# A two-layer cross-attention and feed-forward kernel: a shorter prologue, work moved into the first units, and layer norms of another make

## The chip, the cores and the metric

The kernel runs on one core of a Trainium2 chip. Its engines are TensorE (PE, the matrix products), VectorE (DVE), ScalarE (ACT), GpSimd (POOL) and SyncE (SP, which here only issues transfers); each runs a program of its own, and semaphores order them against each other. The metric is the device time of one launch in microseconds (us), as the median of several runs.

## The reference

The input is x, 2048 tokens of 128 numbers, and a context of 2048 rows of 96. Two layers follow each other, all in fp32:

```python
x = x + xattn0(layernorm(x), ctx)   # 8 heads of 128, every query against all 2048 context rows, output bias bout
x = x + moe(layernorm(x))           # 16 experts, top 4 out of 2 of 4 groups, and a shared expert
x = x + xattn1(layernorm(x), ctx)   # 16 heads of 8, inside batches of 64 tokens, then a relu MLP
x = x + ternary_ffn(layernorm(x))   # ternary weights 512 x 128 and back, gelu, rms norms
```

A layer norm takes mean and variance of each token over its 128 numbers, (x - mean) / sqrt(var + 1e-5), without weights.

## The kernel before

**Tiles.** Tokens lie on partitions, 16 tiles (TT) of 128, in NC = 4 chunks of W = 512 tokens with TC = 4 tiles each. A product of fp32 precision is three matmuls (`mm3`, L1092 to L1094) of operands that are split into a high and a low part.

**First attention.** For each head the query and key weights are folded into one 128 x 96 matrix (A_h, all eight in A_hi and A_lo, the one in use in Acur), and value and output weights into another (B_h, all in Bh). A *unit* is one head and one chunk of queries: 32 units. A unit has 8 *slots* (PAIRS), each for a pair of key blocks. In slot s PE makes the scores of pair s + 2 and the values product of pair s, and in slots 0 to 5 (3, 3, 3, 3, 3, 1 of them, `MX_SLOTS`) the first-pass scores of the next unit (`max_scores`, L1125), whose maxima the softmax needs. Those go through two PSUM banks: DVE reduces each (`max_block`, L827), and PE waits for the reduction before it writes that bank again. ACT takes the exponentials (`exps`), the low part of the probabilities (`p_low`) comes from POOL for pairs 0 and 1 of a unit (L426) and from DVE for the others (L842). At the end of a unit DVE adds the head's part to x (`add_head`, L852). Each engine's loop over heads 0 to 6 is a hardware loop (`Fori`); the last head is written out.

**Prologue.** All of this comes before unit 0: the A products of eight heads; the layer norm of all four chunks (DVE: `ln_centre`, `ln_sums`, `ln_scale`, `ln_low`; ACT: `ln_square`, `ln_root`, `ln_high`; PE: `ln_turn`, the transposes at L1099); the projections of chunks 0 and 1 (`project`); the splits of the context; the 16 first max blocks, with a B product (L1169) after every second one; constants and masks on POOL (L349 to L386), the sums and thresholds of the ternary weights on DVE; and the output bias, which ACT loads as a broadcast (L505) and POOL adds to x (L404). The transfers of x are issued by ACT, those of the weights and of the transposed context (ctxT) by SP.

**Later layer norms.** They have the numbers k = 2 (after the first attention, partly inside its last head), 3 (after the experts) and 4 (after the second attention, where `rms_scale` also folds in the rms norm of the ternary layer). Each has a square root on ACT for all 16 tiles at once and a table load for it. After the attention POOL sets the arrays pick, coef_split and V (L448 to L453), and ACT fills V before it takes the high parts of the turned tokens. At the end `tern_rms` (ACT, square root) and `tern_add` (DVE) scale the result and add it to x.

Of the kernel before, what the change touches and what calls it, by code (L numbers as in the profile page):

```python
# [5 lines left out]
P = 128  # L6
# [7 lines left out]
def two_layer_xattn_ffn(nc: bass.Bass, t, out):  # L14
# [39 lines left out]
    with stack:  # L54
# [11 lines left out]
        def sems(prefix, names):  # L66
# [21 lines left out]
        stage = sb("weight_stage", [P, FT * P])  # L88
        gate = sb("gate", [P, 2 * E], F32R)
# [52 lines left out]
        sel_a = sbp("sel_hi_rows", [P, FT - 1, P])  # L142
        sel_b = sbp("sel_lo_rows", [P, FT - 1, P])
# [55 lines left out]
        def unit_rows(t):  # L199
# [5 lines left out]
        ld_bout, ld_ctx, ld_w0, ld_b0, ld_l1, ld_stage = sems("loaded", "bout ctx qk0 vo0 l1 stage")  # L205
# [3 lines left out]
        ctx_hi_done, ctx_lo_done, A_done, A_hi_done, A_lo_done, B_zero, B_done, B_copied = sems(  # L209
            "pro", "ctx_hi ctx_lo A A_hi A_lo B_zeroed B B_copied")  # L210
        abs_done, alpha_done, thr_done, tern_done, w_split, masks_done, x_biased = sems(
            "weights", "abs alpha thr ternary split masks x_biased")
        ln_c, ln_sq, ln_var, ln_std, ln_n, ln_T, ln_hi, ln_lo = sems(
            "ln", "centred squared var std normed transposed hi lo")
# [17 lines left out]
        rms_root = sem("rms_root")  # L232
# [11 lines left out]
        CREDIT = 2  # L244

# [38 lines left out]

        def bank4(b):

            return ps[:, b, :].rearrange("p (a d) -> p a d", a=TC)
# [15 lines left out]
        A_BANK = 4  # L303
# [5 lines left out]


        @block.sync
        def _(sp):
            sp.dma_start(wq0[:], t["wq0"]).then_inc(ld_w0, 16)
            sp.dma_start(wk0[:], t["wk0"]).then_inc(ld_w0, 16)
            sp.dma_start(ctxT[0:C, :], t["ctxT"]).then_inc(ld_ctx, 16)
# [19 lines left out]
        C_REST = 6  # L335
        LD_W0, LD_CTX, LD_B0, LD_L1 = 2 * 16, 2 * 16, 2 * 16, 9 * 16
# [3 lines left out]
        def _(pool):  # L340
            links = [0]

            def link(ins):
# [5 lines left out]
            pool.memset(ctx_k[:, :, C:C + 1], 1.0).then_inc(c_ones, 1)  # L349
            pool.wait_ge(c_ones, 1)  # L350
            pool.memset(ctxT[C:C + TC, :], 1.0).then_inc(c_ones, 1)
            pool.wait_ge(c_ones, 2)
            pool.memset(f32(q_lo[C:C + TC, :, :]), 0.0).then_inc(c_rest, 1)
            pool.wait_ge(c_rest, 1)
# [11 lines left out]
            link(pool.memset(Bh[:], 0.0))  # L366
            pool.memset(Bh[C:C + 1, :, D:D + 1], 1.0).then_inc(B_zero, 1)
            pool.wait_ge(B_zero, 1)
            pool.memset(half_mean[:], 0.5 / (P * FF)).then_inc(c_rest, 1)
            pool.memset(ones_col[:], 1.0).then_inc(c_rest, 1)  # L370

            link(pool.memset(mask16[:], 1.0))
            link(pool.affine_select(out=mask16[:], in_=mask16[:], compare_op=ALU.is_ge, fill=0.0, base=0,
                                    pattern=[[-HD, H1]], channel_multiplier=1))
            pool.affine_select(out=mask16[:], in_=mask16[:], compare_op=ALU.is_ge, fill=0.0, base=HD - 1,
                               pattern=[[HD, H1]], channel_multiplier=-1).then_inc(c_rest, 1)
            link(pool.memset(earlier[:], 1.0))
            pool.affine_select(out=earlier[:], in_=earlier[:], compare_op=ALU.is_gt, fill=0.0, base=0,
                               pattern=[[1, 4], [-1, 4]], channel_multiplier=0).then_inc(c_rest, 1)

            for s, base in ((sel_a, 0), (sel_b, -2 * E)):
                link(pool.memset(s[:], 1.0))
                v = s[:].rearrange("e t (h f) -> e t h f", h=2)
                link(pool.affine_select(out=v, in_=v, compare_op=ALU.is_equal, fill=0.0, base=base,
                                        pattern=[[-2, FT - 1], [-1, 2], [0, P // 2]], channel_multiplier=1))
            pool.tensor_tensor(sel[:], sel_a[:], sel_b[:], ALU.add).then_inc(c_rest, 1)  # L386

            def current_head(h, after):

                if after is not None:  # L390
                    pool.wait_ge(proj_done, after)
# [4 lines left out]
            pool.wait_ge(A_lo_done, 1)  # L396
            current_head(0, None)
            pool.wait_ge(ctx_hi_done, 1)
            pool.tensor_tensor(ctxT_lo[:], ctxT[:], f32(ctxT_hi[:]), ALU.subtract).then_inc(ctx_lo_done, 1)
            pool.wait_ge(ctx_hi_done, 2)  # L400
            pool.tensor_tensor(ctx_lo[:], ctx_k[:], f32(ctx_hi[:]), ALU.subtract).then_inc(ctx_lo_done, 1)
            pool.wait_ge(ln_c, NC)
            pool.wait_ge(ld_bout, 16)
            pool.tensor_tensor(x[:], x[:], bout[:].unsqueeze(1).broadcast_to([P, TT, D]), ALU.add).then_inc(x_biased, 1)  # L404
# [24 lines left out]
            def pool_body(h, weights=None, last=False):  # L429
# [11 lines left out]
            pool_body(0, weights=[split_some((0,)), split_some((1,)), split_some((2,)), split_some((3,))])  # L441
# [5 lines left out]
            pool.wait_ge(mx_read, NMX + NI * MXI - NMX)  # L447
# [17 lines left out]

            pool.wait_ge(masks_done, 1)
# [10 lines left out]
            o1_low(NC - 1)  # L477


        @block.scalar  # L480
        def _(act):
# [3 lines left out]
            def ln_square(k, n):  # L485
                act.wait_ge(ln_c, NC * (k - 1) + n + 1)
                nc.scalar.activation(tiles(sq, n), tiles(xc, n), ACT.Square).then_inc(ln_sq, 1)

# [4 lines left out]
            def ln_root(k):  # L493
                act.wait_ge(ln_var, NC * k)
                nc.scalar.activation(row_std[:], row_var[:], ACT.Sqrt, bias=eps_ln[:], scale=1.0 / D).then_inc(ln_std, 1)

            def ln_high(k):
                for n in range(NC):
                    act.wait_ge(ln_T, NC * (k - 1) + n + 1)
                    copy(chunk(xT_hi, n), ps[:, LN_BANK[k] + n, :]).then_inc(ln_hi, 1)  # L500
# [1038 lines left out]
```

## Time and profile before

| | us |
|---|---|
| median of 3 runs (lowest, highest) | 1234.53 (1231.95, 1235.24) |
| the profiled execution: its time, its span | 1233.42, 1231.6 |
| prologue, to the first values product | 55.15 |
| first attention, to the last addition to x | 954.39 |
| experts, to the first transpose of layer norm 3 | 1082.48 |
| second attention, to the last scaled tokens of layer norm 4 | 1197.49 |

The mean granted TensorE clock of the profiled execution is 0.971 of full speed. The span is the time from the first to the last instruction; the difference to the execution's time, 1.8 us, lies around it.

### The profile page before, as it was taken

To read this page: it belongs to the slowest core of one execution; us is meant where nothing else is said; L and a number is where in the kernel's file an instruction comes from. 1 tells how busy PE (TensorE), PEld (TensorE's weight loads), DVE (VectorE), ACT (ScalarE), POOL (GpSimd) and SP (SyncE) were. 2 spreads that over 40 slices of the span, in tenths; PEclk is the share of its full clock that TensorE was granted. 3 is DMA by queue.
4 is the path that set the end of the run, shared out by engine and by line. 5 is a ranking of instruction groups with operands and counts; after the bars stand their busy time and mean duration, and the time that the engine had idled before them with its cause. 6 is when DMAs were issued, how large, how long until landed. Compare 5 with 4: busy or idle time off the path is not lost.

```text
span 1231.6 us, 16057 instructions
## 1 busy us (share of the span) xinstructions
PE 1137.3 (92%) x5354; PEld 852.6 (69%) x5354; DVE 890.3 (72%) x1396; ACT 697.2 (57%) x860; POOL 268.1 (22%) x169
## 2 busy tenths in 40 slices
PE   2899999999999999999999999999998799877857
PEld 2577777777777777777777777777776677645546
DVE  6677777776667777777666677777774678878868
ACT  2455555555665555555566555555566454455656
POOL 6422221321122111111112211111111100065500
PEclk9899999999999999999999999999999899968979
DMA  6000000000000000000000000000000000000001
GB/s 167 20 20 20 3 9 0 0 0 0 0 0 0 0 0 0 0 0 0 0 0 0 0 0 0 0 0 1 1 1 1 1 1 1 1 1 1 1 0 35
DMA packets 9108, 8.72 MB, mean 7 GB/s; under 512 B 3026, under 2 KB 7828, under 8 KB 8980
## 3 DMA queue, kind: packets, MB, share of 16 engines
q1 hardware_dynamic: 4756, 6.40, 1.7%
q10 hardware_dynamic: 4320, 1.90, 0.6%
q8 instruction: 19, 0.31, 0.1%
q14 instruction: 13, 0.11, 0.0%
HBM read 7.25 MB, written 1.05 MB: 7 GB/s over the span
## 4 chain that ended last, share of the span: by engine, by line
PE 80%; DVE 11%; ACT 3%; issue 3%; DMA 1%; POOL 1%; DVEq 0%; ACTq 0%
PE ps L1092 21%; PE ps L1094 21%; PE ps L1093 21%; PE ps L1125 10%; PE ps L1247 2%; DVE max_part L827 2%; DVE gmax L1001 1%; PE ps L1099 1%; DVE gsum L1008 1%; DMA x_tok<-in_x_dram 1%; DVE act_lo L969 1%; DVE x_centred L786 1%; PE ps L1131 1%; DVE row_sum L770 1%; PE ps L1460 1%
## 5 line engine op out<-in xcount | busy, mean ns | idle before, releaser
L530 ACT ACTIVATE p_hi<-ps 128x1024 fp32r<-128x1024 f32 x256 | 263.0, 1027 | 361.4 <-PE ps L1094 361.4
L827 DVE TENSOR_REDUCE max_part<-ps 128x1 f32<-128x512 f32 x512 | 336.6, 684 | 80.3 <-PE ps L1125 80.0
L426 POOL TENSOR_TENSOR p_lo<-p_full,p_hi 128x1024 fp32r<-128x1024 f32 x64 | 152.0, 2396 | 709.3 <-ACT p_full L536 709.3
L536 ACT ACTIVATE p_full<-ps 128x1024 f32<-128x1024 f32 x256 | 261.0, 1019 | 0.0
L842 DVE TENSOR_TENSOR p_lo<-p_full,p_hi 128x1024 fp32r<-128x1024 f32 x192 | 241.3, 1257 | 8.8 <-ACT p_full L536 7.8
L1125 PE MATMUL ps<-ctxT_hi,q_hi 96*128 96x512 f32 x512 | 204.6, 410 | 6.5 <-DVE max_part L827 5.4
L1092 PE MATMUL ps<-q_hi,ctxT_hi 100*128 100x512 f32 x512 | 205.7, 402 | 0.5 <-DVE threshold L872 0.5
L1092 PE MATMUL ps<-p_hi,ctx_hi 128*97 128x512 f32 x512 | 204.1, 399 | 1.4 <-POOL p_lo L426 0.8
L1094 PE MATMUL ps<-q_hi,ctxT_lo 100*128 100x512 f32 x512 | 203.1, 397 | 0.0
L1093 PE MATMUL ps<-q_lo,ctxT_hi 100*128 100x512 f32 x512 | 202.3, 395 | 0.0
L1094 PE MATMUL ps<-p_hi,ctx_lo 128*97 128x512 f32 x512 | 201.8, 394 | 0.0
L1093 PE MATMUL ps<-p_lo,ctx_hi 128*97 128x512 f32 x512 | 201.1, 393 | 0.0
L1125 PEld LDWEIGHTS ps<-ctxT_hi,q_hi 96*128 96x128 f32 x512 | 97.2, 190 | 48.8 <-DVE max_part L827 23.7
L848 DVE RECIPROCAL recip_den<-ps 128x4 f32<-128x4 f32 x32 | 5.9, 184 | 167.3 <-PE ps L1247 167.3
L1092 PEld LDWEIGHTS ps<-q_hi,ctxT_hi 100*128 100x128 f32 x512 | 97.4, 190 | 23.5 <-ACT p_full L536 0.6
L1093 PEld LDWEIGHTS ps<-q_lo,ctxT_hi 100*128 100x128 f32 x512 | 97.6, 191 | 22.1
L1094 PEld LDWEIGHTS ps<-q_hi,ctxT_lo 100*128 100x128 f32 x512 | 96.5, 189 | 22.5
L1092 PEld LDWEIGHTS ps<-p_hi,ctx_hi 128*97 128x97 f32 x512 | 83.6, 163 | 40.5 <-DVE p_lo L842 10.1
L1094 PEld LDWEIGHTS ps<-p_hi,ctx_lo 128*97 128x97 f32 x512 | 82.7, 162 | 35.5
L1093 PEld LDWEIGHTS ps<-p_lo,ctx_hi 128*97 128x97 f32 x512 | 83.9, 164 | 31.1
L969 DVE TENSOR_TENSOR act_lo<-act_full,act_hi 128x512 fp32r<-128x512 f32 x60 | 42.1, 703 | 8.0 <-ACT act_hi L483 7.4
L458 POOL TENSOR_SCALAR kT<-act_full,mask_pair 128x512 f32<-128x512 f32 x12 | 20.2, 1686 | 122.6 <-ACT act_full L483 122.6
(244 smaller groups left out, 1259.0 us busy)
## 6 DMA issues: line engine op xcount, KB each, us to landing
weight_stage<-in_w_dram SPq DMA_DIRECT2D x3, 576.0 KB, 3.4
x_tok<-in_x_dram ACTq DMA_DIRECT2D x4, 256.0 KB, 12.6
out_dram<-x_tok SPq DMA_DIRECT2D x4, 256.0 KB, 2.3
ctxT<-in_ctxT_dram SPq DMA_DIRECT2D x1, 768.0 KB, 8.8
ctx_k<-in_ctx_dram ACTq DMA_DIRECT2D x1, 768.0 KB, 10.6
wq0T<-in_wq_dram SPq DMA_DIRECT2D x1, 512.0 KB, 4.1
wo<-in_wo_dram SPq DMA_DIRECT2D x1, 512.0 KB, 10.2
wk0T<-in_wk_dram SPq DMA_DIRECT2D x1, 384.0 KB, 5.8
```

The lines of the kernel that those rows point to most:

```text
L426: pool.tensor_tensor(p_lo[:, j % 4, :], p_f[:, j % 2, :], f32(p_hi[:, j % 4, :]), ALU.subtract).then_inc(pl_pool_done, 1)
L458: pool.tensor_scalar(batches(kT1, n)[:, :, j, :], act_f[:, n].rearrange("p (b m) -> p b m", m=M), mask_pair[:, j:j + 1], None, ALU.mult).t ...
L530: nc.scalar.activation(p_hi[:, j % 4, :], src, ACT.Exp, scale=SCORE0).then_inc(ph_done, 1)
L536: nc.scalar.activation(p_f[:, j % 2, :], src, ACT.Exp, scale=SCORE0).then_inc(pf_done, 1)
L827: nc.vector.reduce_max(mx_part[:, k // NC, k % NC:k % NC + 1], ps[:, max_bank(k, first), :], axis=AX).then_inc(mx_read, 1)
L842: nc.vector.tensor_tensor(p_lo[:, j % 4, :], p_f[:, j % 2, :], f32(p_hi[:, j % 4, :]), ALU.subtract).then_inc(pl_done, 1)
L969: nc.vector.tensor_tensor(act_lo[:, u % 4, :], act_f[:, u % 4, :], f32(act_hi[:, u % 4, :]), ALU.subtract).then_inc(lo_done, 1)
L1092: mm(o, l_hi, r_hi, start=start, stop=False)
L1093: mm(o, l_hi, r_lo, start=False, stop=False)
L1094: return mm(o, l_lo, r_hi, start=False, stop=stop)
L1125: mm(ps[:, max_bank(k, first), :], q_hi[0:C, i % 2, qt * P:(qt + 1) * P], ctxT_hi[0:C, kc * W:(kc + 1) * W], start=True, stop=True).then_i ...
L1247: last = mm(y_tiles[:, k, 0:D + 1], o_sb[:, k * P:(k + 1) * P], b_h, start=True, stop=True)
```

## The change

- The prologue makes only A of head 0, the layer norm and projection of chunks 0 and 1 and the first maxima. The A products of the other heads stand between the first eight max blocks, the B products behind blocks 10 to 13.
- Head 0 is taken out of the hardware loop. Its units 0 and 1 hold the layer norm of chunks 2 and 3 (statistics in slot 2, scaling and transposes in slot 3, low parts in slot 4), unit 2 the sums and thresholds of the ternary weights, unit 3 the head masks. POOL makes the later constants in unit 0.
- SP holds the transfer of ctxT, and all behind it, until chunk 1 of x has landed. The bias goes into a row of Bh that the products of a unit read anyway; its broadcast and its addition are gone.
- Every layer norm takes mean and variance from BN_STATS and BN_AGGR on DVE and scales with one TENSOR_SCALAR per tile. The inverse root is a power on POOL (`inverse_root`), but for chunks 0 and 1 at the start, where ACT takes the root and DVE the reciprocal. ACT's squares and its table loads for roots are gone. Layer norms 2 to 4 are scaled chunk by chunk.
- At the end DVE reads the sums of squares (`tern_mean`) and POOL takes the root.

```diff
         def _(sp):
+            sp.wait_ge(ld_x[1], 16)
+            sp.dma_start(ctxT[0:C, :], t["ctxT"]).then_inc(ld_ctxT, 16)
...
+            sp.wait_ge(B_zero, 1)
+            sp.dma_start(Bh[C:C + 1, 0, 0:D], t["bout"]).then_inc(ld_bout, 16)
...
         def _(pool):
-            pool.tensor_tensor(x[:], x[:], bout[:].unsqueeze(1).broadcast_to([P, TT, D]), ALU.add).then_inc(x_biased, 1)
+            def inverse_root(k, n):
+                pool.wait_ge(ln_var, NC * (k - 1) + n + 1)
+                i = slice(n * TC, (n + 1) * TC)
+                pool.tensor_tensor(row_scale[:, i], row_var[:, i], powers[:, 0, :], ALU.pow).then_inc(ln_root, 1)
+                if k == 4:
+                    pool.tensor_tensor(row_rms[:, i], mean_var[:, i, 1], powers[:, 1, :], ALU.pow).then_inc(rms_root, 1)
...
+                    if first and qb < 2:
+                        inverse_root(1, qb + 2)
+                    if last and qb:
+                        inverse_root(2, qb - 1)
...
-            pool.wait_ge(mx_read, NMX + NI * MXI - NMX)
+            inverse_root(2, NC - 1)
             pool.memset(pick[:, :, E:E + 1], -1.0)
...
+            for n in range(NC):
+                inverse_root(4, n)
+            for n in range(NC):
+                pool.wait_ge(std_done, n + 1)
+                i = slice(n * TC, (n + 1) * TC)
+                pool.tensor_tensor(row_rms[:, i], row_std[:, i], powers[:, 1, :], ALU.pow).then_inc(rms_total, 1)
...
         def _(act):
-            act.dma_start(bout[:], t["bout"].broadcast_to([P, D])).then_inc(ld_bout, 16)
             act.dma_start(ctx_k[:, :, 0:C], t["ctx"].rearrange("(i p) c -> p i c", p=P)).then_inc(ld_ctx, 16)
...
+            for n in range(NC):
+                copy(chunk(ctxT_hi, n), chunk(ctxT, n)).then_inc(ctxT_hi_done, 1)
...
         def _(dve):
+            def ln_stats(k, n):
+                for j in range(TC):
+                    last = nc.vector.bn_stats(tile_stats[:, j, :], x[:, n * TC + j, :])
+                link(last)
+                for j in range(TC):
+                    last = nc.vector.bn_aggr(mean_var[:, n * TC + j, :], tile_stats[:, j, :])
+                link(last)
+                nc.vector.tensor_scalar(row_var[:, n * TC:(n + 1) * TC], mean_var[:, n * TC:(n + 1) * TC, 1], LN_EPS, None,
+                                        ALU.add).then_inc(ln_var, 1)
...
+                for j in range(n * TC, (n + 1) * TC):
+                    last = nc.vector.tensor_scalar(xc[:, j, :], x[:, j, :], mean_var[:, j, 0:1], row_scale[:, j:j + 1],
+                                                   ALU.subtract, ALU.mult)
+                last.then_inc(ln_n, 1)
...
         def _(pe):
+                        if first_head and s == LN_TURN and qb < 3:
+                            pe.wait_ge(ql_done, i + 2)
+                            if qb < 2:
+                                ln_turn(1, qb + 2)
+                            else:
+                                alpha()
                         if s == 5 and more:
+                            if first_head and qb < 2:
+                                pe.wait_ge(ln_lo, qb + 3)
```

Where instructions moved, by the order in which each engine issues them. First DVE in unit 0, slots 2 and 3, before (L827 is a max block, L842 the low part of a pair, REGISTER_ALU an address):

```order
L827 TENSOR_REDUCE max_part<-ps 128x1
L819 REGISTER_ALU
L820 TENSOR_TENSOR q_lo<-ps,q_hi 96x512
L824 REGISTER_ALU
L827 TENSOR_REDUCE max_part<-ps 128x1
L841 REGISTER_ALU
L842 TENSOR_TENSOR p_lo<-p_full,p_hi 128x1024
```

The same place of the changed kernel, where L847 is a max block and L862 the low part of a pair:

```order
L847 TENSOR_REDUCE max_part<-ps 128x1 x2
L840 TENSOR_TENSOR q_lo<-ps,q_hi 96x512
L789 BN_STATS tile_stats<-x_tok 128x6 x4
L792 BN_AGGR mean_var<-tile_stats 128x2 x4
L794 TENSOR_SCALAR row_var<-mean_var 128x4
L847 TENSOR_REDUCE max_part<-ps 128x1
L862 TENSOR_TENSOR p_lo<-p_full,p_hi 128x1024
L847 TENSOR_REDUCE max_part<-ps 128x1 x2
L808 TENSOR_SCALAR x_centred<-x_tok,mean_var,row_scale 128x128 x4
L847 TENSOR_REDUCE max_part<-ps 128x1
```

Nine instructions stand between q_lo and the first max block of slot 3, and four more behind slot 3's last one. Then PE in the prologue before, from its first product to the first B product (L1169):

```order
L1110 MATMUL ps<-wk0T,wq0T 128x96 x8
L1099 MATMUL ps<-ident,x_centred 128x128 x16
L1092 MATMUL ps<-xT_hi,A_current 96x512
L1093 MATMUL ps<-xT_lo,A_current 96x512
L1094 MATMUL ps<-xT_hi,A_current 96x512
L1125 MATMUL ps<-ctxT_hi,q_hi 128x512 x2
L1169 MATMUL ps<-wo,wv0T 96x128
```

And PE in the prologue of the changed kernel (L1158 and L1213 are A products, L1149 transposes, L1170 a first max block):

```order
L1158 MATMUL ps<-wk0T,wq0T 128x96
L1149 MATMUL ps<-ident,x_centred 128x128 x4
L1142 MATMUL ps<-xT_hi,A_current 96x512
L1143 MATMUL ps<-xT_lo,A_current 96x512
L1144 MATMUL ps<-xT_hi,A_current 96x512
L1149 MATMUL ps<-ident,x_centred 128x128 x4
L1170 MATMUL ps<-ctxT_hi,q_hi 128x512
L1213 MATMUL ps<-wk0T,wq0T 128x96
```

Of 16 transposes four stand ahead of the first projection now, four behind it, and eight are in units 0 and 1; one A product is left ahead of them. Last, POOL in unit 0 of the changed kernel, from the low parts of pairs 0 and 1 (L447) through the power (L423) to the gate's split (L431); before, the split followed the low parts at once:

```order
L447 TENSOR_TENSOR p_lo<-p_full,p_hi 128x1024 x2
L423 TENSOR_TENSOR row_scale<-row_var,powers 128x4
L402 MEMSET half_mean 128x128
...
L413 MEMSET spare 128x1024
L415 AFFINE_SELECT spare<-spare 128x1024
L413 MEMSET spare 128x1024
L415 AFFINE_SELECT spare<-spare 128x1024
L417 TENSOR_TENSOR sel<-spare 128x1024
L431 CAST gate<-weight_stage 128x16
```

All constants that stood in the prologue for later stages stand behind the power of chunk 2 now.

## Rows read from the trace of the kernel before

**Rows 1.** Windows, columns: stretch, length, busy us (count) per engine, PEclk, DMA.

```profile
46.50:51.30 4.80, 4.79 (x11) 3.64 (x12) 1.66 (x5) 2.12 (x3) 0.00 (x0) 0.50 0.00 0
...
55.00:83.00 28.00, 27.85 (x123) 21.05 (x124) 19.38 (x29) 16.44 (x18) 5.13 (x5) 1.00 0.06 22
```

**Rows 2.** Waits of PE, 55 to 930 us: instruction <- releaser: us in total, times, longest us.

```profile
PE ps L1125 <- DVE max_part L827: 5.4, 5, 1.6
```

**Rows 3.** DVE timeline, prologue; columns: start, us, instruction, operands, idle before.

```profile
5.69 0.69 DVE L770 TENSOR_REDUCE row_sum<-x_tok 128x4 f32<-128x512 f32 x1 [5.69 <-DMA x_tok<-in_x_dram]
...
14.07 1.85 DVE L771 TENSOR_SCALAR row_mean<-row_sum 128x4 f32<-128x4 f32 x1
...
23.13 6.87 DVE L786 TENSOR_TENSOR x_centred<-x_centred,row_scale 128x512 f32<-128x512 f32 x4
...
34.22 9.91 DVE L827 TENSOR_REDUCE max_part<-ps 128x1 f32<-128x512 f32 x16 [1.44 <-PE ps L1125]
```

**Rows 4.** PE timeline, first values product, layer norm 3, sums of the end.

```profile
55.15 0.47 PE L1092 MATMUL ps<-p_hi,ctx_hi 128*97 128x512 f32 x1 [0.34 <-POOL p_lo L426]
...
1082.48 3.57 PE L1099 MATMUL ps<-ident,x_centred 128*128 128x128 f32 x16 [1.74 <-DVE x_centred L786]
...
1223.53 1.02 PE L1460 MATMUL ps<-ones_col,hidden_sq_sum 128*128 128x1 f32 x8 [1.98 <-ACT row_std L744]
```

**Rows 5.** ACT timeline, prologue and the start of the second stage.

```profile
3.38 5.92 ACTq L505 DMA_DIRECT2D bout_bc<-in_bout_dram  x1
...
9.84 1.28 ACT L491 ACT_TABLE_LOAD   x1 [9.84 <-issue]
...
22.32 1.89 ACT L483 ACTIVATE ctxT_hi<-ctxT 100x2048 fp32r<-100x2048 f32 x1
...
959.95 3.15 ACT L483 ACTIVATE V<-ps 64x256 f32<-64x256 f32 x8 [1.03 <-POOL V L453]
```

**Rows 6.** DMA issues of the page: the transposed context, KB, us to landing.

```profile
ctxT<-in_ctxT_dram SPq DMA_DIRECT2D x1, 768.0 KB, 8.8
```

**Rows 7.** DVE timeline, units 0 and 1 of head 0.

```profile
65.59 0.68 DVE L827 TENSOR_REDUCE max_part<-ps 128x1 f32<-128x512 f32 x1
66.19 1.21 DVE L842 TENSOR_TENSOR p_lo<-p_full,p_hi 128x1024 fp32r<-128x1024 f32 x1
...
69.02 0.69 DVE L827 TENSOR_REDUCE max_part<-ps 128x1 f32<-128x512 f32 x1 [0.43 <-PE ps L1125]
...
82.29 1.13 DVE L852 SCALAR_TENSOR_TENSOR x_tok<-ps,recip_den,x_tok 128x128 f32<-128x128 f32 x4
...
87.22 3.14 DVE L842 TENSOR_TENSOR p_lo<-p_full,p_hi 128x1024 fp32r<-128x1024 f32 x1
```

**Rows 8.** POOL timeline, prologue, head 0, end of attention.

```profile
13.56 2.34 POOL L386 TENSOR_TENSOR sel<-sel_hi_rows,sel_lo_rows 128x1024 fp32r<-128x1024 f32 x1
...
52.72 4.73 POOL L426 TENSOR_TENSOR p_lo<-p_full,p_hi 128x1024 fp32r<-128x1024 f32 x2 [9.93 <-ACT p_full L536]
...
57.67 0.22 POOL L412 TENSOR_TENSOR gate<-weight_stage,gate 128x16 fp32r<-128x16 f32 x1
...
86.61 2.68 POOL L412 TENSOR_TENSOR expert_weights<-weight_stage,expert_weights 128x1152 fp32r<-128x1152 f32 x1
...
954.45 0.13 POOL L448 MEMSET pickable<- 128x16 f32 x1 [20.20 <-DVE x_tok L852]
```

**Rows 9.** DVE timeline after attention, places of layer norms 3, 4 and the end.

```profile
976.61 1.32 DVE L939 MAX8 top<-pickable 128x8 f32<-128x16 f32 x16
...
1077.35 0.69 DVE L975 TENSOR_TENSOR x_tok<-x_tok,ps 128x512 f32<-128x512 f32 x1 [2.41 <-PE ps L1099]
...
1176.54 0.68 DVE L975 TENSOR_TENSOR x_tok<-x_tok,ps 128x512 f32<-128x512 f32 x1
...
1194.99 2.50 DVE L786 TENSOR_TENSOR x_centred<-x_centred,row_scale 128x512 f32<-128x512 f32 x4
...
1223.41 0.17 DVE L1072 TENSOR_SCALAR row_rms<-row_std 128x12 f32<-128x12 f32 x1 [0.37 <-ACT row_std L744]
```

More of the change, by code:

```diff
@@ L365, in _ @@
                                pattern=[[-1, W]], channel_multiplier=P).then_inc(c_ident, 1)
[L366 to L386, printed above, removed]
             def current_head(h, after):
-                if after is not None:
-                    pool.wait_ge(proj_done, after)
+                pool.wait_ge(proj_done, after)
                 pool.tensor_copy(Acur[:, 0, :], A_hi[:, bass.ds(h, 1), :].rearrange("p a c -> p (a c)"))
@@ L427, in p_low, with pool_body @@
                                    ALU.subtract).then_inc(pl_pool_done, 1)
-            def pool_body(h, weights=None, last=False):
+            def pool_body(h, weights=None, first=False, last=False):
                 for qb in range(NC):
@@ L584, in _ @@
                 v_copy(r)
-            ln_high(2)
+            for n in range(NC):
+                ln_high(2, n)
             def silu(u):
@@ L633, in _ @@
             k1_out(1)
-            ln_high(3)
+            for n in range(NC):
+                ln_high(3, n)
             def q1_out(n):
@@ new lines, in rms_scale @@
+            def rms_scale(n):
+                i = slice(n * TC, (n + 1) * TC)
+                dve.wait_ge(rms_root, n + 1)
+                link(nc.vector.tensor_tensor(row_rms[:, i], row_scale[:, i], row_rms[:, i], ALU.mult))
+                link(nc.vector.tensor_scalar(row_rms[:, i], row_rms[:, i], RMS_EPS, None, ALU.add))
+                link(nc.vector.reciprocal(row_rms[:, i], row_rms[:, i]))
+                link(nc.vector.tensor_tensor(row_scale[:, i], row_scale[:, i], row_rms[:, i], ALU.mult))
@@ L854, in add_head @@
                 last.then_inc(mx_read, 1)
+            q_low(0, 0)
             for k in range(NMX):
@@ L900, in dve_body @@
                             add_head(qb, i)
-            with dve.Fori(0, H0 - 1) as h:
-                dve_body(h, False)
-            dve_body(H0 - 1, True)
+            dve_body(0, first=True)
+            with dve.Fori(1, H0 - 1) as h:
+                dve_body(h)
+            dve_body(H0 - 1, last=True)
             dve.wait_ge(mx_read, NI * MXI)
-            ln_centre(2, NC - 1)
-            ln_sums(2, NC - 1)
-            ln_scale(2)
-            ln_low(2)
+            ln_stats(2, NC - 1)
+            ln_scale(2, NC - 1)
+            for n in range(NC):
+                ln_low(2, n)
             dve.wait_ge(lg_done, 1)
@@ L1268, in _ @@
                 values_rows(r)
-            ln_turn(2)
+            for n in range(NC):
+                ln_turn(2, n)
             pe.wait_ge(w_split, 2 * len(to_split))
@@ L1341, in _ @@
                 mm(ps[:, n, :], wk1[:], chunk(ctxT[0:C + 1, :], n), start=True, stop=True).then_inc(kT_done, 1)
-            ln_turn(3)
+            for n in range(NC):
+                ln_turn(3, n)
             def project1(n):
@@ L1438, in _ @@
             mlp_back(3)
-            ln_turn(4)
+            for n in range(NC):
+                ln_turn(4, n)
             pe.wait_ge(tern_done, 2)
```

399 lines of the change are left out of this document (219 added, 180 removed).

## The prediction, made before the changed kernel ran

> **What bounds the kernel now.** I read the windows of busy time first. PE is busy for 27.85 of the 28.00 us of the first unit, at full granted clock [rows 1]. So a unit takes what PE takes, and whatever is put into one costs its PE time and each stall it causes. The waits confirm it for the other units: from 55 to 930 us PE lost 5.4 us to maxima that DVE had not yet reduced, in 5 waits of at most 1.6 us [rows 2]. Before 55.15 us PE makes no values product [rows 4]; there the reader is to follow the chain of single steps in the timelines. Between the stages (layer norms 2, 3 and 4) DVE is the engine that PE waits for.
>
> So the change exchanges a latency-bound prologue for work in units where PE has no time to give. Layer norms 2 to 4 and the end are separate terms.
>
> **Term 1, the prologue.** Before, DVE gets the first chunk at 5.69 us, starts the 16 first maxima at 34.22 [rows 3], and values begin at 55.15 [rows 4]: 20.93 us from maximum to values.
>
> The new chain to the first maximum has two arms. Arm one is chunk 0: statistics (priced under term 2 at 1.8) end at 7.5. The root waits for ACT, whose fifth DMA issue before lasted from 3.38 to 9.30 with the table load of 1.28 behind it [rows 5]. The fifth is now another transfer; ended with the fourth issue the root would be free at once, ended as before it starts at 10.6. I take the middle, an end near 8, and the root done at 9.8. Reciprocal and scaling .9, four transposes .9, high and low part 1.3, three products and the high part of q 2.7 bring it to about 15.6. Arm two is ctxT, which SP now issues when chunk 1 of x is there. Before, DVE had that chunk by 13.35, with 768 KB of ctxT on the way beside it; issue to landing of ctxT was 8.8 [rows 3, 6]. Without that load I take the chunk at 8.5, between 5.69 and 13.35, ctxT at 17.0, its first quarter split in 1.89 / 4 = .47 [rows 5], and a maximum at 18.0. Arm two ends last.
>
> From there to values I keep the 20.93 and change three things: the seven A products between the maxima and a clock that falls when PE waits for DVE's maxima (4.80 us at half clock stand at 46.50 [rows 1]) cost 1.0; q_low stands ahead of the maxima, -.6; the second projection stands behind the first scores, -1.3. That is 20.0, values at 38.0, and the term is 38.0 - 55.15 = **-17.1**. Bounds: with ctxT early, arm one sets the first maximum at 16.8 (-18.3); with the chunk no earlier than 13.35 it comes at 13.35 + 8.8 + 1.0 = 23.1 (-12.0).
>
> **Term 2, head 0.** None of BN_STATS, BN_AGGR and the scaling stands in the trace. For four BN_STATS of 128 x 128 the nearest row is four operations of that size in 1.13 us; the lower bound is one reduction of 512 columns, .68 [rows 7]. For four BN_AGGR, sixteen MAX8 over 16 columns take 1.32 [rows 9], so .33, and four small operations of .17 give .68; I take .5. With .17 for adding epsilon, statistics are 1.8 (1.2 to 2.0). Four scalings: .7 (to 1.13).
>
> The Trainium skill ("VectorE: DVE Perf Modes", the section on the TRN2 errata) says that an SBUF operand costs a fixed latency per instruction, which many small tiles pay each, and gives 58 cycles plus the columns at 0.96 GHz. An estimate from it is .19 us for 128 columns, .78 for four, so statistics of 1.4 and a sum .8 lower; the rule speaks against four tiles where one operation of 512 columns stood.
>
> In unit 0 the maxima of slots 3 and 4 start at 65.59 and 69.02, a slot of 3.43 in which DVE idles .43 [rows 7]. Statistics stand ahead of slot 3's first maximum, the scaling behind its last. DVE reaches the end of the scaling at 65.59 + 1.8 + 3.0 (three maxima at .6, one low part 1.2) + .7 = 71.1; PE would finish slot 3 some .9 before the next maximum, at 68.1, and its transposes queue there, with all scores behind them. That is a stall of 3.0, the waits for late maxima within it, plus .5 for transposes: 3.5 for each of units 0 and 1. The low part of the tokens (.69 in slot 4) lies in the .43 idle and in the slack of slots 6 and 7, where no maxima stand.
>
> Behind the power POOL runs its constants back to back. DVE and POOL disturb each other: a low part of 1.21 takes 3.14 beside POOL's 2.68, and a four-column operation of .17 takes 1.85 and ends at 15.92, with POOL's addition at 15.90 [rows 3, 7, 8]. I add 2.0 in unit 0, about one such wait (1.85); lower bound 0, upper bound 6.6, the sum of the two fills, two selections and the addition (2.34 [rows 8]; the others about 1 each).
>
> The Trainium skill ("SBUF — State Buffer", "Who interferes with whom") says that whichever of a GpSimd instruction and a contending VectorE instruction starts first holds the shared ports for its whole length. The 1.85 row agrees; the rule alone would add one such wait per POOL instruction met, which is rival 1.
>
> In unit 2 the sum of the ternary weights stands ahead of slot 3's maxima: 1024 columns, as a low part has, so 1.2 [rows 7], all of it late for PE. Unit 3, four small operations, .5. Together 7.0 + 2.0 + 1.2 + .5 = **+10.7** (5.5 to 16).
>
> **Term 3, the power on POOL.** The trace shows none. Bounds: .22 for a 128 x 16 operation, 2.37 for one of 128 x 1024 [rows 8]; with four columns I take .5, near the lower row. After attention, POOL's fills began at 954.45, right at the last addition to x, and ACT's filling of V waited for POOL's last fill [rows 5, 8]. Now the power stands ahead of them, and ahead of it statistics: 1.8 + .5 = **+2.3**. In the experts three statistics replace a sum, a mean and a subtraction (about .2 more each, DVE being needed at once): **+.6**.
>
> **Term 4, layer norm 3.** PE's sixteen transposes began at 1082.48 after 1.74 idle for DVE [rows 4]. Twelve can now start when PE is free, at 1080.74, since chunks 0 to 2 are scaled earlier: **-1.7**. The last four want addition (to 1078.04 [rows 9]) + 1.8 + power + .7 by 1083.4, so a power up to 2.9 is hidden.
>
> **Term 5, layer norm 4.** DVE takes from 1176.54 to 1197.49, 20.95 us [rows 9], with waits for ACT's squares inside. Now: four additions 2.8, four statistics 7.2, two other operations 1.3, four times scaling .7 and its four small operations .85 (.17 each and their gaps [rows 9]) 6.2, waits .4: 17.9, **-3.0**.
>
> **Term 6, the end.** DVE's mean of the last chunk stands ahead of the scaling of the other three, so that now waits for the last sums on PE (eight in 1.02 [rows 4]) and a small operation, against .37 idle before [rows 9]: with the handovers **+1.2**.
>
> **The sum** is -17.1 + 10.7 + 2.3 + .6 - 1.7 - 3.0 + 1.2 = -7.0, so 1226.4 against the execution's own 1233.42. That one lies 1.1 below the median of the runs; on the median's scale I predict **1227**. A change under 0.3%, 3.7 us, can't be told from none by measuring here.
>
> **Rivals.**
> 1. *The first units give nearly all back.* Each scaling and low part meets another POOL instruction, so 6.6 instead of 2.0 (+4.6); unit 1 meets the weight split (+1.5), and PE's clock falls after its two stalls: 2.4 us each if as long as the 4.80 at half clock [rows 1]. For it: DVE has .43 idle per slot. Against it: PE idles only 3 us at once. Time 1232 to 1238. Chance .23.
> 2. *Slower: the power is dear.* It stands ahead of POOL's fills once and twice per chunk in layer norm 4. A power of p us costs p - .5 in the first place and, past .75, about 2 (p - .75) in the second; in the units and layer norm 3 it is hidden to about 3. It eats the gain of 7 at p = 3.1, and 4 us give 1227 + 3.5 + 6.5 + 2 + 1 = 1240. For it: no row shows a power on POOL. Against it: 3.1 is more than 1024 columns of subtraction cost there. Chance .08.
> 3. *The slots absorb it.* Statistics at 1.2, no contention, stalls of 2 (term 2 at +6), the prologue at -18.3, .6 less in term 3 and 2 less in term 5: about 1218. Chance .13.
> 4. *The prologue stays bound by arrivals.* The chunk comes no earlier than before, and the prologue gives 12.0: 1232. Against it, less competes for the queues. Chance .10.
>
> **How the numbers follow.** The forecast's own range is 1221 to 1231, chance .46. The range reaches to rivals 1 and 3: 1217 to 1237. Faster by over 0.3% (below 1230.8): .45 from the forecast, .13 from rival 3, .04 from rival 4, in all .62. Slower (above 1238.2): .06 from rival 2, .02 from rival 1. The rest, .30, is within.
>
> **What will show it.** Term 1: the first values product near 38, the first maximum near 18, ctxT landing last. Term 2: two waits of PE of about 3 us for DVE's scaled tokens, in units 0 and 1; BN_STATS near .28 each; a scaling that ends with a POOL instruction would speak for rival 1, and a granted clock under 1 in a slice after a stall. Term 3: the length of POOL's power, and fills that start 2.3 after the last addition to x. Terms 4 to 6: no idle ahead of the transposes of layer norm 3, 17.9 us for DVE in layer norm 4, the scaling at the end behind the last sums. I am wrong if the first maximum comes after 21, if a unit loses more than 5 us, or if a power takes over 1.5.

## The result, and the profile after

The changed kernel took 1231.83 us in the median of 20 runs, the kernel before 1234.22 in as many; the ratio is 0.9984 (95% interval 0.9977 to 0.9990). One of the 20 executions of the kernel before, at 1615.98, lies far off the others and is not in the ratio; the median of the other 19 is 1233.93. So the change is 2 us faster. That is less than the 0.3% that I had called the limit of what can be told, though with 20 executions the interval does leave out 1, and it is under a third of the 7 that I had forecast. The profiled execution has a span of 1229.1 us against 1231.6.

Where the two traces stand against each other at eight places (start of the row named, us, but for the last two, which are ends):

| place | before | after | after minus before |
|---|---|---|---|
| first values product | 55.15 | 36.16 | -19.0 |
| unit 0, first addition to x | 82.29 | 70.70 | -11.6 |
| unit 1, first addition | 111.81 | 107.48 | -4.3 |
| last unit, first addition | 953.27 | 950.50 | -2.8 |
| first logits reduced | 970.01 | 971.47 | +1.5 |
| first product behind layer norm 3 | 1085.81 | 1085.69 | -0.1 |
| last scaled tokens of layer norm 4 | 1197.49 | 1194.25 | -3.2 |
| end of the span | 1231.6 | 1229.1 | -2.5 |

The prologue gave 19.0 us, and units 0 and 1 took 14.7 of them back. First PE's rows, timeline of the changed kernel: the first values product, which answers to the first of [rows 4], then two waits of unit 0 and one of unit 1.

```profile
36.16 0.44 PE L1142 MATMUL ps<-p_hi,ctx_hi 128*97 128x512 f32 x1
...
48.68 0.50 PE L1170 MATMUL ps<-ctxT_hi,q_hi 96*128 96x512 f32 x1 [0.59 <-DVE max_part L847]
...
53.80 1.09 PE L1149 MATMUL ps<-ident,x_centred 128*128 128x128 f32 x4 [3.93 <-DVE x_centred L808]
...
89.96 1.08 PE L1149 MATMUL ps<-ident,x_centred 128*128 128x128 f32 x4 [4.56 <-DVE x_centred L808]
```

PE stood still for 3.93 and 4.56 us ahead of the transposes, for tokens that DVE had still to scale. The waits of PE from 30 to 930 us put that beside all others ([rows 2] before):

```profile
PE ps L1149 <- DVE x_centred L808: 8.5, 2, 4.6
PE ps L1170 <- DVE max_part L847: 5.4, 7, 1.6
```

DVE's rows of the same stretch, to be read beside [rows 7]:

```profile
46.56 0.86 DVE L789 BATCH_NORM_STATS2 tile_stats<-x_tok 128x6 f32<-128x128 f32 x4
47.45 0.38 DVE L792 BATCH_NORM_AGGREGATE mean_var<-tile_stats 128x2 f32<-128x6 f32 x4
...
50.87 2.78 DVE L808 TENSOR_SCALAR x_centred<-x_tok,mean_var,row_scale 128x128 f32<-128x128 f32 x4
...
70.70 1.13 DVE L872 SCALAR_TENSOR_TENSOR x_tok<-ps,recip_den,x_tok 128x128 f32<-128x128 f32 x4
...
86.39 3.42 DVE L808 TENSOR_SCALAR x_centred<-x_tok,mean_var,row_scale 128x128 f32<-128x128 f32 x4
```

And POOL's, where the power stands that no row of before showed, and the constants behind it ([rows 8] before):

```profile
48.11 1.03 POOL L423 TENSOR_TENSOR row_scale<-row_var,powers 128x4 f32<-128x4 f32 x1 [8.76 <-DVE row_var L794]
...
50.37 0.95 POOL L413 MEMSET spare<- 128x1024 f32 x1
...
54.90 2.37 POOL L417 TENSOR_TENSOR sel<-spare 128x1024 fp32r<-128x1024 f32 x1
...
953.24 1.01 POOL L423 TENSOR_TENSOR row_scale<-row_var,powers 128x4 f32<-128x4 f32 x1 [15.24 <-DVE row_var L794]
...
956.12 3.66 POOL L482 MEMSET V<- 128x4096 f32 x1
```

The statistics cost what I had thought or less (1.4 us with the epsilon, forecast 1.8), the power 1.0 instead of .5. The scaling is the surprise: 2.78 and 3.42 beside POOL's work, where an undisturbed one takes 1.11. The windows show what PE's clock did ([rows 1] have the columns):

```profile
48.00:54.54 6.54, 2.03 (x9) 1.36 (x9) 5.66 (x9) 1.14 (x2) 6.01 (x12) 0.75 0.00 0
54.54:58.10 3.56, 3.56 (x10) 2.74 (x9) 1.47 (x2) 0.78 (x2) 3.40 (x4) 0.50 0.00 0
90.50:95.50 5.00, 5.00 (x14) 3.82 (x13) 2.42 (x3) 2.03 (x3) 0.00 (x0) 0.50 0.25 98
966.00:972.00 6.00, 6.00 (x28) 5.90 (x28) 0.63 (x2) 0.00 (x0) 0.00 (x0) 0.50 0.00 0
```

After each of the two waits PE works at half clock, 1.2 GHz, for 4 to 5 us, and again behind the attention. There DVE and ACT show the following ([rows 5, 8] before); the rows are the last addition's unit, the scaling of the last chunk, the logits, and ACT's high parts:

```profile
950.50 1.13 DVE L872 SCALAR_TENSOR_TENSOR x_tok<-ps,recip_den,x_tok 128x128 f32<-128x128 f32 x4
...
954.28 5.64 DVE L808 TENSOR_SCALAR x_centred<-x_tok,mean_var,row_scale 128x128 f32<-128x128 f32 x4 [1.12 <-POOL row_scale L423]
...
971.47 0.69 DVE L956 TENSOR_REDUCE logit<-ps 128x256 f32<-128x512 f32 x1 [5.37 <-PE ps L1352]
```

```profile
962.99 2.07 ACT L520 ACTIVATE xT_hi<-ps 128x512 fp32r<-128x512 f32 x4
```

The scaling of 1.1 us takes 5.64 and ends at 959.92; POOL's fill of V ends at 956.12 + 3.66 = 959.78. Only then does ACT fill V, and only behind that take the high parts, at 962.99. From the last unit's first addition to the logits it is 20.97 us, before 16.74. From here on the terms are small: layer norm 3's transposes lose their idle of 1.74 ([rows 4] before), layer norm 4 takes 17.6 us on DVE (1176.68 to 1194.25, before 20.95), and at the end DVE waits 1.30 for the last sums:

```profile
1083.17 1.48 PE L1149 MATMUL ps<-ident,x_centred 128*128 128x128 f32 x12
...
1085.00 0.66 PE L1149 MATMUL ps<-ident,x_centred 128*128 128x128 f32 x4 [0.36 <-DVE x_centred L808]
```

```profile
1176.68 0.68 DVE L1016 TENSOR_TENSOR x_tok<-x_tok,ps 128x512 f32<-128x512 f32 x1
...
1193.13 1.12 DVE L808 TENSOR_SCALAR x_centred<-x_tok,mean_var,row_scale 128x128 f32<-128x128 f32 x4
...
1221.17 0.16 DVE L1107 TENSOR_SCALAR row_std<-ps 128x4 f32<-128x4 f32 x1 [1.30 <-PE ps L1535]
```

### The profile page after: what moved, and what is told of

It is laid out like the page before. It is cut to its first block, busy times and chain, and to the rows that moved or that the text cites. A ratio compares the mean times of both kernels' runs of the same rounds, so it can differ in the third digit from the quotient of the medians.

```text
span 1229.1 us, 15948 instructions
## 1 busy us (share of the span) xinstructions
PE 1138.3 (93%) x5356; PEld 852.0 (69%) x5356; DVE 884.2 (72%) x1537; ACT 681.7 (55%) x838; POOL 289.9 (24%) x192
## 4 chain that ended last, share of the span: by engine, by line
PE 80%; DVE 13%; ACT 2%; issue 2%; DMA 1%; POOL 1%; ACTq 0%; DVEq 0%
PE ps L1142 21%; PE ps L1144 21%; PE ps L1143 21%; PE ps L1170 9%; PE ps L1318 2%; DVE max_part L847 2%; DVE p_lo L862 2%; DVE gmax L1042 1%; DVE x_centred L808 1%; DVE gsum L1049 1%; PE ps L1149 1%; DVE tile_stats L789 1%; PE ps L1374 1%; DMA ctxT<-in_ctxT_dram 1%; PE ps L1176 1%
## 5 line engine op out<-in xcount | busy, mean ns | idle before, releaser
L847 DVE TENSOR_REDUCE max_part<-ps 128x1 f32<-128x512 f32 x512 | 337.1, 684 | 91.7 <-PE ps L1170 91.3
L447 POOL TENSOR_TENSOR p_lo<-p_full,p_hi 128x1024 fp32r<-128x1024 f32 x64 | 152.1, 2397 | 665.6 <-ACT p_full L565 665.6
L862 DVE TENSOR_TENSOR p_lo<-p_full,p_hi 128x1024 fp32r<-128x1024 f32 x192 | 239.4, 1247 | 8.5 <-ACT p_full L565 7.4
L1170 PE MATMUL ps<-ctxT_hi,q_hi 96*128 96x512 f32 x512 | 206.2, 412 | 6.6 <-DVE max_part L847 5.4
L1170 PEld LDWEIGHTS ps<-ctxT_hi,q_hi 96*128 96x128 f32 x512 | 97.7, 191 | 48.8 <-DVE max_part L847 24.0
L423 POOL TENSOR_TENSOR row_scale<-row_var,powers 128x4 f32<-128x4 f32 x14 | 14.7, 1052 | 187.2 <-DVE row_var L794 187.2
```

The source lines that it names most:

```text
L423: pool.tensor_tensor(row_scale[:, i], row_var[:, i], powers[:, 0, :], ALU.pow).then_inc(ln_root, 1)
L447: pool.tensor_tensor(p_lo[:, j % 4, :], p_f[:, j % 2, :], f32(p_hi[:, j % 4, :]), ALU.subtract).then_inc(pl_pool_done, 1)
L847: nc.vector.reduce_max(mx_part[:, k // NC, k % NC:k % NC + 1], ps[:, max_bank(k, first), :], axis=AX).then_inc(mx_read, 1)
L862: nc.vector.tensor_tensor(p_lo[:, j % 4, :], p_f[:, j % 2, :], f32(p_hi[:, j % 4, :]), ALU.subtract).then_inc(pl_done, 1)
L1170: mm(ps[:, max_bank(k, first), :], q_hi[0:C, i % 2, qt * P:(qt + 1) * P], ctxT_hi[0:C, kc * W:(kc + 1) * W], start=True, stop=True).then_i ...
```

## The experiments

Ten kernels, each timed in rounds with the kernel before. All but one are the changed kernel with an edit. Ratios are to the kernel before; the changed kernel's own is 0.9984, so a ratio of 0.9949 is .35%, or 4.3 us, better than that.

| run | median, us | ratio (95% interval) |
|---|---|---|
| e1_quiet_pool | 1227.25 | 0.9949 (0.9937, 0.9962) |
| e1_busy_wait | 1230.00 | 0.9970 (0.9959, 0.9982) |
| e2_quiet_busy | 1228.12 | 0.9953 (0.9939, 0.9967) |
| e1_ln_early | 1220.45 | 0.9894 (0.9879, 0.9908) |
| e2_ln_early2 | 1219.34 | 0.9883 (0.9867, 0.9900) |
| e1_v_first | 1225.42 | 0.9934 (0.9920, 0.9948) |
| e3_fills_order | 1229.78 | 0.9967 (0.9956, 0.9978) |
| e3_before_v | 1235.80 | 1.0023 (1.0014, 1.0033) |
| e2_early2_v | 1213.68 | 0.9838 (0.9824, 0.9851) |
| e2_early2_v_tail | 1211.64 | 0.9831 (0.9813, 0.9848) |

For the first five, the traces give the length of units 0 and 1: unit 0 from the first values product to its first addition to x, unit 1 from there to its own. Before, they are 82.29 - 55.15 = 27.14 and 29.52 us; the table has what each kernel takes above that.

| kernel | unit 0 | unit 1 | both |
|---|---|---|---|
| changed | +7.4 | +7.3 | +14.7 |
| e1_quiet_pool | +5.8 | +3.9 | +9.6 |
| e1_busy_wait | +6.6 | +6.2 | +12.8 |
| e2_quiet_busy | +5.7 | +3.8 | +9.5 |
| e1_ln_early | +3.7 | +0.5 | +4.3 |
| e2_ln_early2 | +0.9 | +0.5 | +1.5 |

**Does POOL make the scaling long?** e1_quiet_pool.

```diff
                     if first and qb < 2:
                         inverse_root(1, qb + 2)
+                        pool.wait_ge(ln_n, qb + 3)
```

> The changed kernel, but POOL starts its constants (unit 0) and its weight split (unit 1) only once DVE has scaled the chunk. Theory: of the 14.7 us that units 0 and 1 lose in the changed kernel, 4.0 come from DVE's scaling meeting POOL (2.78 and 3.42 us instead of 1.10). Then the scalings take 1.1 each, PE's two waits for the scaled tokens fall from 8.5 in all to about 4.5, and the time to 1228; if the shorter waits also leave PE's clock up, to 1224. Rival: what DVE has to do in its full slots sets the loss, and the constants only meet the low parts one slot later: 1231 to 1232, the waits hardly shorter.

Measured: 4.3 us better than the changed kernel. DVE's two scalings and PE's waits in its trace:

```profile
51.50 1.11 DVE L809 TENSOR_SCALAR x_centred<-x_tok,mean_var,row_scale 128x128 f32<-128x128 f32 x4
...
85.34 1.11 DVE L809 TENSOR_SCALAR x_centred<-x_tok,mean_var,row_scale 128x128 f32<-128x128 f32 x4
```

```profile
PE ps L1150 <- DVE x_centred L809: 4.5, 2, 2.3
```

The scalings are 1.11, the waits 4.5 in all, as the theory had it. The meeting with POOL is shown as the cause of 5.0 us in the two units (14.7 - 9.6, unrounded), 4.0 of them in the scalings themselves.

**What does the fallen clock cost?** e1_busy_wait, and then the same with POOL quiet, e2_quiet_busy (7 products instead of 12).

```diff
                             if qb < 2:
+                                for _ in range(12):
+                                    mm(ps[:, Q_BANK, :], q_hi[0:C, i % 2, 0:P], ctxT_hi[0:C, 0:W], start=True, stop=True)
                                 ln_turn(1, qb + 2)
```

> The changed kernel with 12 idle products (128 x 512, about 0.23 us each, into the bank that the transposes then overwrite) on PE ahead of the transposes in units 0 and 1. Theory: behind each wait PE's clock is at half for 3.6 and 4.8 us because PE stood still, which costs 1.8 and 2.1 us. With 2.8 us of work inside waits of 3.9 and 4.6 the clock stays up: 1228. Rival: the clock does not depend on this wait, or the products delay the transposes: 1232 or more.

> Both of two edits: POOL starts constants and weight split only behind DVE's scaling, and PE does 7 idle products (1.6 us) inside the two waits that are left, 2.3 us each. Theory: what is left of the clock's cost there, about 1.8 us per unit, goes, since PE stands still for well under 1 us: 1227.3 - 3.6 = 1223.7, the granted clock at 1.00 behind both transposes. Rival: the clock falls after any such wait, or its fall costs little: 1227.

In e1_busy_wait 1.04 us of the first wait are left and 1.73 of the second:

```profile
54.53 0.66 PE L1149 MATMUL ps<-ident,x_centred 128*128 128x128 f32 x4 [1.04 <-DVE x_centred L808]
...
89.91 0.66 PE L1149 MATMUL ps<-ident,x_centred 128*128 128x128 f32 x4 [1.73 <-DVE x_centred L808]
```

Windows of PE's work behind them:

```profile
54.50:58.10 3.60, 3.57 (x18) 2.88 (x19) 1.94 (x2) 1.84 (x3) 3.52 (x3) 1.00 0.00 0
91.00:95.00 4.00, 4.00 (x13) 2.87 (x12) 2.48 (x4) 2.13 (x3) 0.00 (x0) 0.57 0.19 75
```

Behind the first the clock stays at full, where the changed kernel had .50 in nearly the same stretch; behind the second it falls, though later (after 91 us, in the changed kernel before 89). So with PE kept at work the clock does stay up in the first unit. But the time gained is 1.7 us (0.9970 against 0.9984, whose intervals overlap; 1.9 in the two units), not the 3.8 of the theory, and 1.1 of the 1.9 lie in unit 1, where the clock still fell. In e2_quiet_busy both waits are down to .5 and the clock is 1.00 behind both, and nothing at all is won over e1_quiet_pool (0.9953 and 0.9949; the units +9.5 and +9.6). Its waits tell why:

```profile
PE ps L1171 <- DVE max_part L848: 6.1, 8, 1.6
PE ps L1143 <- DVE p_lo L863: 2.6, 4, 1.4
PE ps L1150 <- DVE x_centred L809: 1.1, 2, 0.5
```

PE, faster now, waits for low parts and maxima (8.7 us, 6.4 in e1_quiet_pool) for which DVE is late. DVE is later by about as much because its low parts now stand beside POOL's constants and weight split, which both kernels have only put off. Two of its rows, a low part of unit 0 and one of unit 1:

```profile
59.04 2.23 DVE L863 TENSOR_TENSOR p_lo<-p_full,p_hi 128x1024 fp32r<-128x1024 f32 x1
...
88.17 2.75 DVE L863 TENSOR_TENSOR p_lo<-p_full,p_hi 128x1024 fp32r<-128x1024 f32 x1
```

In e1_quiet_pool these two took 1.65 and 1.83; a third, 2.13 here, took 1.22 there. So my theory, that the half clock costs half its length, did not hold in these two kernels: what PE gained by the clock it lost in waits for DVE. What the half clock would cost with POOL's work out of these units was not tried.

**Is it DVE's work in the full slots?** e1_ln_early takes statistics, powers and scaling of chunks 2 and 3 out of the units.

```diff
             max_rows(0, 0)
+            for n in (2, 3):
+                dve.wait_ge(ld_x[n], 16)
+                ln_stats(1, n)
+            ln_scale(1, 2)
+            ln_scale(1, 3)
...
-                                    ln_stats(1, qb + 2)
...
-                                ln_scale(1, qb + 2)
```

> The changed kernel, but statistics, power and scaling of chunks 2 and 3 stand behind the first max row in the prologue, where DVE is idle for 7.8 us while PE makes the first scores; transposes, high and low parts stay in units 0 and 1. Theory: the loss of units 0 and 1 is DVE's lateness, POOL's disturbance of it and the clock that follows; all go, PE pays the transposes alone, and 12 us come back: 1220, with no wait for scaled tokens. Rival: what sits in the units disturbs in other ways (constants on POOL, low parts of the tokens, the clock), and 5 us or less come back: 1227; or the values begin later by what was put ahead of them: 1232.

Measured: 1220.45, 11 us better than the changed kernel. Unit 1 is back to +.5, unit 0 to +3.7; what it keeps is one more meeting, rows of DVE and of POOL:

```profile
33.44 6.67 DVE L808 TENSOR_SCALAR x_centred<-x_tok,mean_var,row_scale 128x128 f32<-128x128 f32 x8
```

```profile
34.63 4.85 POOL L449 TENSOR_TENSOR p_lo<-p_full,p_hi 128x1024 fp32r<-128x1024 f32 x2
```

e2_ln_early2 puts the two statistics ahead of the first maxima and the powers ahead of POOL's context split, the scalings staying where they are.

```diff
             q_low(0, 0)
+            for n in (2, 3):
+                dve.wait_ge(ld_x[n], 16)
+                ln_stats(1, n)
             for k in range(NMX):
```

> The early layer norms again, but statistics of chunks 2 and 3 stand ahead of the first maxima (DVE idles 2.4 us there), the powers ahead of POOL's context split, and the scalings alone behind the first max row. In the run before, scaling ended only at 40.1 because it met POOL's low parts (8 scalings in 6.67 us), and PE lost 1.6 us for a late maximum. Theory: scaling ends before POOL's first low part, 2 to 3 us less: 1218. Rival: the first maxima come later by the statistics put ahead of them, and the sum is zero: 1220.5.

Measured: 0.9883 against 0.9894, within each other's intervals. The trace shows the step itself, unit 0 at +.9, but not as the theory had it:

```profile
30.65 6.28 DVE L808 TENSOR_SCALAR x_centred<-x_tok,mean_var,row_scale 128x128 f32<-128x128 f32 x8
```

The eight scalings still met POOL, now in its splits of context and A as well as a low part. They ended at 36.9 instead of 40.1 because they began 2.8 us earlier. Of the 2.8 us that the two units gave, this execution lost 1.1 in unit 2 and .9 behind the attention, which the edit does not touch. In sum the units' loss falls into three parts: 5.0 us go when POOL stays away from the scaling; 8.2 more go when statistics, power and scaling leave the units (9.6 to 1.5, unrounded), and with them the fall of the clock and the last meetings of low parts with POOL; 1.5 are left for transposes, high and low parts.

**What is lost behind the attention?** e1_v_first lets POOL fill V first, take the power, and fill the rest once the chunk is scaled; e3_fills_order only puts the fills of before back ahead of the power; e3_before_v changes the order of the fills in the kernel before.

```diff
-            inverse_root(2, NC - 1)
+            pool.wait_ge(mx_read, NI * MXI)
+            pool.memset(V1[:], 0.0).then_inc(v_zero, 1)
+            inverse_root(2, NC - 1)
+            pool.wait_ge(ln_n, 2 * NC)
             pool.memset(pick[:, :, E:E + 1], -1.0)
...
-            pool.memset(V1[:], 0.0).then_inc(v_zero, 1)
```

> The changed kernel, but after attention POOL fills V first, then takes the power, and fills the other arrays once the last chunk is scaled. Theory: the changed kernel loses 2.6 us here because POOL's fills wait for statistics and power, and 1.6 more up to the logits because PE's clock is low. The high parts of the tokens begin near 958.6 instead of 963.0 and the time falls to 1227.5 or, if the clock recovers too, 1226. Rival: the last scaling and its transposes set this stage, not the fills: at most 1 us, 1231.

> The changed kernel with only the place of the power undone: after attention POOL makes its fills in the order of before, and the power of the last chunk behind them. Theory: the fills start 2.5 us earlier, the scaling meets none of them (1.1 instead of 5.6 us) though it waits for the power, and the high parts start at 960.5 instead of 963.0: 1229.3, or 1228 if PE's clock recovers as well. Rival: the power behind the fills is as late as the fills behind the power: 1231.8.

> The kernel before, with one edit: after attention POOL fills V ahead of the other arrays. If the loss behind attention belongs to the change (statistics and power ahead of POOL's fills), the kernel before has little of it to give: ACT's filling of V starts 1.9 us earlier (958.0 instead of 959.95), and the high parts of the tokens by as much at most, so 1232 against 1234. Rival: the order of the fills was worth the whole 6 us in either kernel: 1228.

Measured: e1_v_first 6.2 us better than the changed kernel, e3_fills_order 2.1. From the last unit's first addition to the logits the traces give 13.7 and 18.3 us, the changed kernel 21.0, the kernel before 16.7. DVE's rows of e1_v_first:

```profile
958.11 1.12 DVE L810 TENSOR_SCALAR x_centred<-x_tok,mean_var,row_scale 128x128 f32<-128x128 f32 x4 [1.12 <-POOL row_scale L423]
...
965.98 0.69 DVE L958 TENSOR_REDUCE logit<-ps 128x256 f32<-128x512 f32 x1 [2.69 <-PE ps L1354]
```

So of the 4.2 us that the changed kernel loses here, 2.6 are the fills' place behind the power. The other 1.6 stay in e3_fills_order, and they are the length of the 32 gate products: 6.8 us there and in the changed kernel, 5.2 in the kernel before. In e3_fills_order they are at half clock, .37 us each, after waits of 2.47 and 1.59; the kernel before has about half of them at .26. Its first gate product and the product behind the last stand below, after the rows of e3_fills_order:

```profile
961.20 0.89 PE L1150 MATMUL ps<-ident,x_centred 128*128 128x128 f32 x4 [2.47 <-DVE x_centred L809]
963.68 0.37 PE L1352 MATMUL ps<-gate,xT_hi 128*128 128x32 f32 x1 [1.59 <-DVE xT_lo L824]
```

```profile
964.59 0.26 PE L1278 MATMUL ps<-gate,xT_hi 128*128 128x32 f32 x1 [2.15 <-DVE xT_lo L801]
...
969.81 0.77 PE L1092 MATMUL ps<-xT_hi,expert_weights 128*128 128x512 f32 x1
```

e1_v_first gains 4.6 us up to the high parts and 2.7 in the gate products, most of which run at full clock in it.

e3_before_v missed on both theories: the kernel before got slower with V first, by .23%. DVE's and PE's rows of it:

```profile
954.17 2.84 DVE L771 TENSOR_SCALAR row_mean<-row_sum 128x4 f32<-128x4 f32 x1
```

```profile
960.53 2.92 PE L1099 MATMUL ps<-ident,x_centred 128*128 128x128 f32 x16 [3.35 <-DVE x_centred L786]
963.99 0.37 PE L1278 MATMUL ps<-gate,xT_hi 128*128 128x32 f32 x1 [0.54 <-DVE xT_lo L801]
```

A mean over four columns takes 2.84 us and ends at 957.01, with POOL's fill of V (953.48 + 3.52 = 957.00). PE waits 3.35 instead of 1.82, and all its gate products take .37. But in e1_v_first a small operation of DVE meets the fill as well: the addition of epsilon takes 2.24 and ends with it, at 956.99. What differs is ACT. First its rows in e3_before_v, then DVE's and ACT's in e1_v_first:

```profile
957.78 0.63 ACT L487 ACTIVATE squares<-x_centred 128x512 f32<-128x512 f32 x1 [5.44 <-DVE x_centred L772]
...
959.37 3.12 ACT L483 ACTIVATE V<-ps 64x256 f32<-64x256 f32 x8
```

```profile
954.75 2.24 DVE L796 TENSOR_SCALAR row_var<-mean_var 128x4 f32<-128x4 f32 x1
```

```profile
957.00 3.15 ACT L522 ACTIVATE V<-ps 64x256 f32<-64x256 f32 x8 [6.20 <-POOL V L477]
```

In the kernel before ACT takes squares and the root ahead of its filling of V, and these wait for DVE's mean; in e1_v_first it has neither and fills V as soon as POOL is done. From the last unit's first addition the high parts come 7.9 us later in e1_v_first, 10.2 in e3_before_v and 9.9 in the kernel before. So the gain of e1_v_first belongs to the new layer norm, which has taken ACT out of this chain.

**Together.** e2_early2_v is e2_ln_early2 with V first; e2_early2_v_tail has also, at the end:

```diff
-            tern_mean(NC - 1)
...
-            tern_add(0, NC - 1)
+            tern_add(0, 2)
+            tern_mean(NC - 1)
+            tern_add(2, NC - 1)
             tern_add(NC - 1, NC)
```

> That kernel, with V filled first after attention as well. The two act in different stages, so the sums add: 1218 - 6.2 = 1212. If the clock behind attention decides instead, it may lose some 1.5 of them: 1213.5.

> That kernel, and at the end DVE scales and adds chunks 0 and 1 before it takes the mean of chunk 3. In the changed kernel DVE idled 1.30 us there for PE's last sums. Theory: .7 us less, 1211.3, if the power of chunk 3 (1.0) then hides behind chunk 2. Rival: it does not, and nothing is won.

Measured: 1213.68 and 1211.64, 1.6% and 1.7% under the kernel before. The gains add nearly in full. That the last edit adds one can't be told from the times (0.9831 against 0.9838); in the traces, from the end of the last sum of squares to the end of the last addition to x, it is 5.5 us against 6.5, and DVE's wait of 1.30 is gone.

## Why the prediction was wrong

The direction was right, and 1231.83 lies in the range, but the forecast of 1227 with its -7 was three times too much. What happened is the first half of rival 1, to which I gave .23: both units met POOL. Its time (1232 to 1238) was just missed, and its price for the clock did not hold. That the time still fell in the range is in part luck: the prologue gave 1.9 more than forecast, while head 0 cost 4.8 more and the stretch behind the attention 1.9 more. Step by step:

- *Term 1, the prologue:* -19.0 where I had -17.1. The mechanism held: ctxT landed last, ahead of the split that starts at 15.56, and values began 19.0 us after the first maximum at 17.14 (forecast 20.0). ACT's fifth issue took 1.37 us instead of my 4.6, and chunk 1 was there sooner than I had assumed (SP issued ctxT behind it at 7.36, I had 8.5). PE made eight A products between the maxima, not the seven that I had counted.
- *Term 2, head 0, is the step that failed:* +10.7 forecast; units 0 to 3 took 15.5 (-19.0 to -3.4, unrounded), 14.7 of it in units 0 and 1, over 7 each, where I had named 5 as the sign of being wrong. "I add 2.0 in unit 0, about one such wait": the meeting with POOL cost 5.0, in both units, since in unit 1 the weight split stands behind the power just as the constants do in unit 0. And the 3.5 per unit for the stall itself is 4.8 in e1_quiet_pool: the scaling is 1.11 instead of .7, and the unit went on losing behind the transposes, where I had it over: in e1_quiet_pool PE ran at half clock there, in e2_quiet_busy it waited for low parts and maxima instead. The slack of slots 6 and 7 that I counted on comes too late for them. Units 2 and 3 cost .9 instead of 1.7. The last head, which holds part of layer norm 2, lost .6 for which I had no term.
- *Rival 1's clock:* 2.4 us per unit was more than the runs with busy waits gave back: 1.7 in both units with one fall gone and one delayed, nothing with both gone, where low parts met POOL instead.
- *Term 3:* the fills behind statistics and power cost 2.6 (forecast 2.3). What I had not priced is PE's clock in the gate products, 1.6, which is read from the rows and was not tested by itself. The experts cost 1.1 instead of .6 (between the logits and the last turn back).
- *Terms 4 to 6:* layer norm 3 gave 2.7 up to its first product (forecast 1.7), of which .5 were lost again up to the scores; layer norm 4 gave 3.4 (3.0); from its last scaled tokens to the end .7 were lost (1.2).
- *Rival 2:* the power is 1.03 us, far from the 3.1 at which it would have decided.

The Trainium skill ("SBUF — State Buffer", "Who interferes with whom") has the rule that a GpSimd instruction and a VectorE instruction that need the shared ports hold them for their whole length, whichever starts first. The trace agrees: a scaling ends at 959.92 with the fill at 959.78, a mean at 957.01 with the fill at 957.00. I had weighed that rule and then added one such wait where it stood for several.

What stays open: how the 8.2 us that go with DVE's work in two units divide between the lateness at the transposes, that in the slots behind them, the clock, and the low parts that still met POOL; and why e1_busy_wait's second wait, 1.73 us behind busy products, let the clock fall where a wait of 1.60 us for a maximum, in unit 2 of the kernel before, had not (granted clock 1.00 from 119 to 124 us).

## What to carry to other kernels

Work that is moved off a path into a loop is free only where the engine that does it has slack in that very place: here DVE idled .43 us in the slots that got the statistics and 5.3 at the end of each unit. Before work of two engines that disturb each other is put side by side, look up in the trace of before what a short instruction took beside the other's, and price each meeting, not one. And price a fallen clock by what stands beside it: in the gate products, where PE waits for nothing, it cost 1.6 us; in the two units, where DVE was late anyway, taking it away gave 1.7 or nothing.

## What the runs showed of the hardware that I had not expected

- POOL's power of four columns takes 1.03 us, where its subtraction of 16 columns took .22 [rows 8].
- A DVE instruction that reads one array from SBUF and scales it (TENSOR_SCALAR) waits even for a POOL fill, which reads nothing: 5.64 us for four that take 1.1 alone, and 2.84 and 2.24 for one of four columns that takes .17 elsewhere.
- PE's clock fell to half after waits of 2.2 to 4.6 us and also after one of 1.7; it did not fall after one of 1.60. With one fall taken away and another delayed the time was 1.7 us shorter; with both taken away, in another kernel, it was the same.
